# A four-layer fused kernel: last stage's products mixed into its first pass, gate folded into Wo, sorting spread over bodies

## What was changed

In the first attention the gate is multiplied into Wo once, in the preparation, and one VectorE instruction adds pP, the bias and x; ScalarE's copy `o` and GpSimd's addition go, and VectorE's transposition of v comes after one more reduction. In the second attention the first xT copy comes ahead of the constants, the sort stands behind body 1's copy of the maxima and the marks are taken one before each half of the row maxima in bodies 1, 2, 3 and N - 2. In the last stage six tiles' products (MIX) stand in the first pass, one tile's after every second tile; the masks are derived in two halves of eight tiles, the first within the first pass; the ten other tiles get their bias by an additional matmul and are masked straight from PSUM.

```diff
@@ preparation, VectorE
             dve.tensor_tensor(a0.gbo[:, :], a0.bias[:, 3:4], sh.tanh_g[:, 0:1], ALU.mult)
+            dve.wait_ge(a0.w_ready, 1)
+            dve.tensor_scalar(a0.wT[:, 3, :], a0.wT[:, 3, :], sh.tanh_g[:, 0:1], None, ALU.mult)
@@ first attention, GpSimd
-                    if past(0, 4):
-                        pool.wait_ge(added, it - 3)
...
-                    pool.tensor_tensor(xt, xt, o[:, :], ALU.add).then_inc(added, 1)
@@ first attention, PE, ahead of the K projection
-                            pe.wait_ge(out_copied, it - 2)
+                            pe.wait_ge(added, it - 2)
@@ first attention, ScalarE
-                    act.activation(o[:, :], pP[:, :], ACT.Identity, scale=sh.tanh_g[:, 0:1], bias=gbo[:, :]).then_inc(out_copied, 1)
@@ first attention, VectorE
+                largest(3)
                 if live(0):
...
                     dve.transpose(vT[:, :, :, :].rearrange("p j r d -> p (j r d)"), v[:, :]).then_inc(vT_ready, 1)
-                largest(3)
-                if live(-4):
-                    dve.wait_ge(added, it - 3)
-                    dve.bn_stats(sh.stats[:, it - 4, :], sh.x[:, it - 4, :])
+                if live(-3):
+                    t = it - 3
+                    dve.wait_ge(out_done, t + 1)
+                    dve.scalar_tensor_tensor(sh.x[:, t, :], pP[:, :], gbo[:, :], sh.x[:, t, :], ALU.add, ALU.add).then_inc(added, 1)
...
                 largest(5)
+                if live(-3):
+                    dve.wait_ge(added, it - 2)
+                    dve.bn_stats(sh.stats[:, it - 3, :], sh.x[:, it - 3, :])
@@ second attention, VectorE
             normalize(0, 0)
+            dve.wait_ge(x_turned, 1)
+            dve.tensor_copy(xT[:, :, :], pX[:, :, :]).then_inc(xT_copied, 1)
...
                     i.then_inc(max_copied, 1)
+                if isinstance(it, int) and it == 1:
+                    next_weights.sort(dve)
...
                     for b in range(BPT):
+                        if isinstance(it, int) and (1 <= it < 4 or it == N - 2):
+                            next_weights.mark_codes(dve, (2 * (it - 1) + b if it < 4 else 6 + b,))
                         for gp in range(2):
...
-                if isinstance(it, int) and it == 1:
-                    next_weights.sort(dve)
-                if isinstance(it, int) and 1 <= it < 4:
-                    next_weights.mark_codes(dve, range(3 * it - 3, min(3 * it, NU)))
@@ sort
+        st.mark(dve.memset(self.share[:, :].bitcast(F32), 1.0 / 64))
+        st.done(dve.tensor_copy(self.bias_parts[:, :], self.bias[:, :]))
+        st.mark(dve.tensor_tensor(self.bias_parts[64:P, :], self.bias[64:P, :], self.bias_parts[64:P, :], ALU.subtract))
@@ last stage, PE
+            def multiply(t):
+                if t >= MIX:
+                    pe.matmul(bank_of(t)[:, :], w_in.share[:, :], w_in.bias_parts[:, :], start=True, stop=False)
+                for n, (a, w) in enumerate(((xh, Wh), (xh, Wl), (xl, Wh))):
+                    for k in range(KD):
+                        mm = pe.matmul(bank_of(t)[:, :], a[:, t, k, :], w[:, k, :], start=(t < MIX and n == 0 and k == 0),
+                                       stop=(n == 2 and k == KD - 1))
+                mm.then_inc(product, 1)
             for t in range(N + 1):
                 if t < N:
+                    turn(t)
                 if t:
+                    distances(t - 1)
+                if t >= 4 and t % 2 == 0 and t // 2 - 2 < MIX:
+                    u = t // 2 - 2
+                    if u == 0:
+                        pe.wait_ge(w_copied, KD)
+                    if u >= 3:
+                        pe.wait_ge(product_used, u - 2)
+                    multiply(u)
+            pe.wait_ge(product_used, MIX)
+            for t in range(MIX, N):
...
+                multiply(t)
+                if n == 2:
+                    pe.wait_ge(used_ready, HALVES)
+                    for h in range(HALVES):
+                        mm = pe.matmul(pCount, sh.ones[:, :], used[:, h, :], start=(h == 0), stop=(h == HALVES - 1))
+                    mm.then_inc(counted, 1)
@@ last stage, ScalarE, in the loop over tiles
+                if t == TH + 2:
+                    deviations(0)
+                if t == TH + 4:
+                    exponentials(0)
+                    act.activation(warm[:, :], sh.eps[:, :], ACT.Sqrt)
+            deviations(1)
+            exponentials(1)
@@ last stage, VectorE, in the loop over tiles
+                if t >= 5 and t % 2 == 1 and (t - 5) // 2 < MIX:
+                    take((t - 5) // 2)
+                if t == TH + 1:
+                    centre(0)
+                if t == TH + 3:
+                    lower(0)
+                if t == TH + 5:
+                    choose(0)
             take_dots(N - 1)
+            centre(1)
+            lower(1)
+            choose(1)
...
             for t in range(N + 1):
                 if t < N:
                     mask(t)
-                if EARLY + t < N:
-                    take(EARLY + t)
                 if t:
                     finish(t - 1)
```

More of the change, by code:

```diff
@@ L436, in first_attention @@
         den, rec, yraw, yn = sb("den", [P, D]), sb("rec", [P, D]), sb("yraw", [P, D]), sb("yn", [P, D])
-        o = sb("o", [P, D])
         pP = pb("pP", [P, D])
@@ L444, in first_attention @@
             sem(n) for n in ("scored", "maxed", "lowered", "exped", "flipped", "weighed"))
-        y_copied, den_copied, inverted, normed, out_done, out_copied, added = (
-            sem(n) for n in ("y_copied", "den_copied", "inverted", "normed", "out_done", "out_copied", "added"))
+        y_copied, den_copied, inverted, normed, out_done, added = (
+            sem(n) for n in ("y_copied", "den_copied", "inverted", "normed", "out_done", "added"))
         block = c.enter_context(nc.Block())
@@ L480, in body @@
                         pool.tensor_tensor(VM[rows, a, :, :, 0, n, :], vT[rows, :, :, :], ones, ALU.mult).then_inc(spread, 1)
[L481 to L485, removed]
-                    pool.tensor_tensor(xt, xt, o[:, :], ALU.add).then_inc(added, 1)
-            over_tiles(pool, body, 0, 3)
+            over_tiles(pool, body, 0, 0)
         @block.tensor
@@ L737, in body @@
                     flip(it, 2)
-            over_tiles(dve, body, 0, 4, reach=2)
+            over_tiles(dve, body, 0, 3, reach=2)
 def first_ffn(nc, io, sh, next_weights):
@@ L1376, in body @@
                                              sh.x[:, t, :], ALU.mult, ALU.add).then_inc(added, 1)
-                if live(0):
+                if live(0) and past(0, 1):
                     dve.wait_ge(x_turned, it + 1)
@@ L1452 @@
 NU = C // CG
-VAR_STEPS = 5
 RING = 7
-EARLY = 4
+MIX = 6
+HALVES = 2
+TH = N // HALVES
 class SecondFfnWeights:
@@ L1463, in __init__ @@
         sem = lambda n: c.enter_context(nc.semaphore("f1_" + n))
-        self.books_in = sb("books_in", [P, NU, SUB])
+        self.books_in = sh.f0w[:, NU * D:NU * (D + SUB)].rearrange("p (u n) -> p u n", u=NU)
         self.codes, self.cents = sh.f0w[:, 0:NU * D].bitcast(I32).rearrange("p (u n) -> p u n", u=NU), sb("cents", [P, NU, NCL], I32)
         self.bias, self.lnw = sb("bias", [P, D]), sb("lnw", [P, NCL])
-        self.books, self.bh, self.bl = sb("books", [P, NU, P]), sb("bh", [P, NU, P], F32R), sb("bl", [P, NU, P], F32R)
+        self.books = sh.f0w[:, (MIX + 7) * D:(MIX + 9) * D].rearrange("p (u n) -> p u n", u=NU)
+        self.bh, self.bl = sb("bh", [P, NU, P], F32R), sb("bl", [P, NU, P], F32R)
         self.code_id, self.code_idf = sb("code_id", [P, 1], I32), sb("code_idf", [P, 1])
+        self.share, self.bias_parts = sb("share", [P, P], F32R), sb("bias_parts", [P, D], F32R)
         self.hot, self.hotc = sb("hot", [P, NU, D], F32R), sb("hotc", [P, NU, NCL])
@@ L1521, in second_ffn @@
         free = lambda at, n: sh.f0w[:, at * D:(at + n) * D]
-        y, ym, xn = (free(at, n).rearrange("p (b n) -> p b n", b=n) for at, n in ((0, RING), (RING, 2), (RING + 2, 2)))
-        xT = free(RING + 4, 2).rearrange("p (b k n) -> p b k n", b=2, k=KD)
-        dots, cen, z = (free(RING + 6 + n, 1).rearrange("p (t c) -> p t c", t=N) for n in range(3))
+        y, ym, xn = (free(at, n).rearrange("p (b n) -> p b n", b=n) for at, n in ((0, MIX), (MIX, 2), (MIX + 2, 2)))
+        xT = free(MIX + 4, 2).rearrange("p (b k n) -> p b k n", b=2, k=KD)
+        dots, cen, z = (free(MIX + 6 + n, 1).rearrange("p (t c) -> p t c", t=N) for n in range(3))
         (mean, var, std, rs, rs2, top, total, kept, keep_t) = (sb(n, [P, N]) for n in ("mean", "var", "std", "rs", "rs2", "top", "total", "kept", "keep_t"))
         t1, t2, warm = sb("t1", [P, N]), sb("t2", [P, N]), sb("warm", [P, 1])
-        used, keep_c = sb("used", [P, NCL]), sb("keep_c", [P, NCL])
+        used, keep_c = sb("used", [P, HALVES, NCL]), sb("keep_c", [P, NCL])
         banks = [pb(f"bank{n}", [P, D]) for n in range(8)]
         pW, pX, pDot = banks[0:2], banks[3:5], banks[5:7]
```

(119 more changed lines are left out.)

## The computation

```python
x = x + tanh(g_xattn[0]) * L0_xattn(layernorm(x), ctx, ...)   # windowed attention over 512 positions, 8 heads, window 16
x = x + tanh(g_ffn[0])   * L0_ffn(layernorm(x), ...)          # int4 / int8 / ternary feed-forward
x = x + tanh(g_xattn[1]) * L1_xattn(layernorm(x), ctx, ...)   # 32 query heads, 8 key heads of 16
x = x + tanh(g_ffn[1])   * L1_ffn(layernorm(x), ...)

def L1_ffn(x, codebooks, bias, ln_weight, codes, centroids):   # the last stage
    cw = expand(centroids, codebooks)                          # 32 centroids of 512
    dots = x2 @ cw.T
    dots = (dots - mean(dots)) * rsqrt(var(dots) + 1e-5) * ln_weight
    m = softmax(dots) > 0.5                                    # rows x 32 clusters
    qmask, cmask = any(m, axis=-1), any(m, axis=0)             # rows kept; clusters used by any row
    kmask = repeat(cmask, 16)
    y = x2 @ expand(codes, codebooks).T + bias                 # 2048 x 512 x 512
    return y * (qmask[:, None] & kmask[None, :])
```

## Where the time went without the edit

| What | Value |
|---|---|
| Median of 3 runs | 955.0 us (954.97 to 955.7) |
| Profiled execution, time / span | 955.83 us / 954.1 us |
| Busy share of the span: PE, DVE, ACT, POOL | 85%, 75%, 62%, 14% |
| First attention, 300 to 360 us: sum of DVE's groups | 49.9 us of 60 |
| Same stretch: ACT's output copy (L644) / POOL's addition (L486), mean | 777 ns / 1,269 ns |
| Second attention: marks at the ends of bodies 2 and 3 (L1508) | 1.27 us, 0.87 us |
| Same: DVE's wait for the score rows in body 2 | 1.18 us, 1.09 us |
| Last stage, granted PE clock in the slices from 858 to 906 us | 0.6 |
| Last stage: last product ends / last addition to x ends | 943.83 us / 950.98 us |

### One profiled run, no edit

One profiled execution on the slowest core, in us unless ns is written; L12 is line 12 of the kernel. 1 busy time (PEld: TensorE's weight loads), 2 busy tenths in 40 slices (PEclk: granted clock), 3 DMA queues, 4 the chain that ended last, 5 costly groups with the idle time before them and its releaser, 6 DMA issues. The chain is left out here.

```text
span 954.1 us, 17697 instructions
## 1 busy us (share of the span) xinstructions
PE 808.7 (85%) x6404; PEld 597.5 (63%) x6404; DVE 718.8 (75%) x1372; ACT 595.1 (62%) x1145; POOL 129.3 (14%) x137
## 2 busy tenths in 40 slices
PE   0368999999999996299999667999999999959995
PEld 0246767666666764155656256777777777638984
DVE  6467678777778778689998667778788887845577
ACT  0865678887878776588888424575666657534300
POOL 5013423432342242000000010000000000000000
PEclk9968999999999998599999868999999999976698
DMA  8600000000000000330000060000000000000013
GB/s 304 252 12 12 12 24 12 12 11 22 11 11 11 12 2 1 89 48 1 0 0 0 1 131 23 12 12 23 11 22 11 16 17 1 1 1 1 1 53 123
DMA packets 20143, 31.44 MB, mean 33 GB/s; under 512 B 5185, under 2 KB 6337, under 8 KB 20097
## 3 DMA queue, kind: packets, MB, share of 16 engines
q1 hardware_dynamic: 19600, 30.76, 10.7%
q10 hardware_dynamic: 336, 0.07, 0.0%
q0 software_dynamic: 160, 0.00, 0.0%
HBM read 26.63 MB, written 4.19 MB: 32 GB/s over the span
## 5 line engine op out<-in xcount | busy, mean ns | idle before, releaser
L678 DVE TENSOR_REDUCE a_nmax<-a_pM 128x8 fp32r<-128x384 f32 x128 | 70.2, 549 | 75.4 <-PE a_pM L501 73.1
L499 PE MATMUL a_pM<-a_KM,a_QD 128*128 128x192 f32 x512 | 116.1, 350 | 1.8 <-PEq L89 1.1
L480 POOL TENSOR_TENSOR a_VM<-a_vT,ones 32x544 f32<-32x544 f32 x64 | 87.1, 1361 | 182.1 <-DVE a_vT L717 178.5
L524 PEld LDWEIGHTS a_pY<-a_ET,a_VM 128*64 128x64 f32 x2176 | 73.7, 140 | 47.0 <-issue 38.2
L499 PEld LDWEIGHTS a_pM<-a_KM,a_QD 128*128 128x128 f32 x512 | 83.9, 193 | 16.3 <-issue 10.0
L575 ACT ACTIVATE a_E<-a_pM 128x384 f32<-128x384 f32 x128 | 62.7, 491 | 43.9 <-PE a_pM L508 42.9
L524 PE MATMUL a_pY<-a_ET,a_VM 128*64 128x48 f32 (+2 forms) x2176 | 86.6, 227 | 0.6 <-ACT a_yraw L600 0.6
L686 DVE STREAM_TRANSPOSE a_ET<-a_E 128x1024 f32<-128x1024 f32 x64 | 78.2, 1223 | 0.0
L1195 PE MATMUL a_pX<-a_xT,a_wq 128*128 128x128 f32 x512 | 69.9, 293 | 8.8 <-DVE a_xT L1379 8.8
L1195 PEld LDWEIGHTS a_pX<-a_xT,a_wq 128*128 128x128 f32 x512 | 64.0, 203 | 13.2 <-DVE a_xT L1379 10.3
L1435 DVE TENSOR_REDUCE a_nmax<-a_pM 128x8 f32<-128x512 f32 x64 | 41.2, 686 | 31.6 <-PE a_pM L1199 31.6
(11 more groups left out here) (312 smaller groups left out, 1810.0 us busy)
## 6 DMA issues: line engine op xcount, KB each, us to landing
a_ctx<-in_ctx SPq DMA_DIRECT2D x32, 256.0 KB
x<-in_x SPq DMA_DIRECT2D x4, 1024.0 KB, 9.5
out<-x SPq DMA_DIRECT2D x16, 256.0 KB, 2.0
w_raw_down<-in_L_ffn_w_down SPq DMA_DIRECT2D x4, 688.0 KB, 13.9
w_raw_gate<-in_L_ffn_w_gate SPq DMA_DIRECT2D x1, 2560.0 KB, 19.0
w_raw_up<-in_L_ffn_w_up SPq DMA_DIRECT2D x1, 2560.0 KB, 17.3
f0w<-in_L_ffn_codes SPq DMA_DIRECT2D x4, 512.0 KB, 8.8
a_wq_in<-in_L_xattn_Wq SPq DMA_DIRECT2D x1, 1024.0 KB, 5.8
```

The source lines that it names most:

```text
L480: pool.tensor_tensor(VM[rows, a, :, :, 0, n, :], vT[rows, :, :, :], ones, ALU.mult).then_inc(spread, 1)
L499: pe.matmul(p[:, i, :, :], QD[:, a, t, :, :].rearrange("p n t -> p (n t)"), KM[:, a, :, TB * t:TB * t + W0], start=(i == 0), stop=False, s ...
L524: mm = pe.matmul(pY[a][r // 2][rows, lo:hi], VM[:, a, j, r, :, :, :].rearrange("p e n d -> p (e n d)"), ET[:, r, at:at + hi - lo], start=( ...
L678: dve.tensor_reduce(nmax[:, m, :], pM[m % NBM][:, :, :, :].rearrange("p i r c -> p (i r) c"), AX.X, ALU.max, negate=True).then_inc(maxed, 1)
```

## Expected

TensorE, or what it waits for, was taken to set the pace in all three stages; 955 - 7 (first attention) - 9 (second attention) - 4 (last stage) = 935 us, range 924 to 946.

## Measured

New time over old: 0.969, so faster.

The changed kernel takes 925.31 us (924.1 to 926.92) against 954.99 us for the kernel before: 0.969 of its time, with an interval of 0.968 to 0.970. That is 29.7 us less, where 20 us had been forecast.

| Stretch | Before | After | Difference | Forecast |
|---|---|---|---|---|
| start to second attention | 549.4 us | 540.5 us | -8.8 us | -7 us |
| second attention | 304.1 us | 293.5 us | -10.6 us | -9 us |
| last stage to end of span | 100.6 us | 91.2 us | -9.5 us | -4 us |

A forecast was written before the change was run, and what follows sets the result against it.

The forecast's parts named there:

- the K projection's wait goes: First attention: TensorE's wait for ScalarE's output copy, about 0.6 us a tile, vanishes over 13 tiles or so; about -7 us.
- sort and marks leave the path: Second attention: sort and three marks, 4.7 us on the path, move into VectorE's idle gaps; with the earlier copy about -9 us.
- The first tile's earlier copy: Second attention: the copy at 556.18 behind the constants can come some 5 us earlier; counted as 3 us.
- moving products moves work, and only the tail is saved: Last stage: TensorE never waits, ten bias matmuls add 2.3 us, shorter tail gains; net -3, with denser work's clock -4 us.
- The tail: Last stage: VectorE works 7.1 us after the last product and should then need about 2 us.
- a small bonus: Last stage: denser work may also lift the first pass's 0.6 clock, taking the net from -3 to -4 us.
- 72 products at the low clock: Last stage, slower case: clock stays at 0.6, mixed products take about 0.45 us instead of 0.228, +16 us; slower overall 0.06.
- stalls by the half masks: Last stage, same slower case: VectorE's half masks stall the first pass by another 8 us, ending at about 960 us.

## Looking back

### Why the forecast pointed the right way, and why its sum was 10 us short

The change makes the kernel 29.7 us faster, and this comes from three places of like size: with the first attention put back alone the kernel took 936.0 us, with the second attention put back 935.4 us, with the last stage put back 934.6 us, against 925.3 us for the change. The measured time lies inside the range that was given (924 to 946 us), but only 1.3 us above its lower end; the sum was 935 us. That the range held is in part luck, as the last stage's term was less than half of what it measured.

- *First attention: the K projection's wait goes, -7 us.* The mechanism was right. The projection had waited twelve times in this stage, 7.4 us in all, and after the change it never waits; VectorE's new addition (0.72 us) found its place. The twelve full tiles went from 18.80 to 18.07 us and gained 8.8 us, a little more than the waits. Two things were missed. The last three tiles, where the pipeline runs empty, took 29.7 us instead of 27.4 and gave 2.3 us back; the cause of that stays open. The other is the first tile: there PE ran at half its clock from 83 to 89 us before and does not after. These stretches (columns: stretch, length, busy time and records of PE, PEld, DVE, ACT and POOL, PE clock, share of DMA, GB/s) are of the kernel before, and then of the kernel after:

```profile
83.00:89.00 6.00, 6.00 (x15) 4.11 (x15) 2.94 (x4) 3.79 (x7) 0.17 (x1) 0.50 0.01 5
```

```profile
83.00:89.00 6.00, 4.80 (x22) 3.16 (x22) 4.40 (x6) 4.26 (x8) 1.61 (x2) 1.00 0.11 44
```

  It brought 1.6 us. PE had waited for VectorE's row maxima just ahead of it, 2.27 us before and 1.67 us after, as the tile's VectorE work stands in another order now. That the shorter wait kept the clock up was not tried by itself. All three traces with the old first attention show the half clock there and none of the four with the new one does, but in one of the three it lasted only half as long, behind a wait of 2.53 us, and cost 0.4 us.
- *Second attention: sort and marks leave the path, -9 us.* Right in place and nearly in size. The sort went into a gap of 5.13 us and filled it; from the second body's V to the third's it is 6.4 us less, where 4.7 us had been counted for the sort and three marks. The first tile's earlier copy brought 2.8 us (3 had been counted). With the old order alone put back the kernel was 10.1 us slower, of which the sort's three new bias operations, on the path there, are 1.2 us.
- *Last stage: moving products moves work, and only the tail is saved, -4 us.* This is the term that was mis-sized: it measured -9.5 us. The tail came as forecast: after the last product VectorE needs 2.0 us (920.1 to 922.1), where it needed 7.1. But PE no longer sets the end: from the count of the used clusters on (899.00 us) VectorE masks and adds sixteen tiles without a pause, 1.46 us each, so by this trace a faster second pass alone would gain nothing more. The pure second pass took 30.3 us, near the 13 x 0.228 us a tile that ten tiles give (29.6). The pass was wrong. With 72 products at 0.228 us it would have taken 32.3 + 16.4 = 48.7 us; it took 42.9 us, 5.8 us less. The first 48 products behind the pass, which had started at the low clock, took 12.52 us before, where 48 x 0.228 gives 10.9: another 1.6 us. The forecast had read the times of the transpositions and distances (2.46 us a tile) as fixed and named the clock only as a small bonus; its 0.6 was the mean of whole slices, and the pass itself had 0.52. But they were the times of a halved clock: the mixed pass has 1.00 in most of it, and a tile takes 1.3 us there. With the products behind the pass, and all else of the change kept, the clock of the pass was 0.50 and the kernel took 935.4 us: mixing is worth 10.1 us, and without it nothing measurable is left of the stage's gain. PE was idle equally long in both passes (2.0 us) and busy 11.6 us longer without the mixing. With 72 unread products added to the pass of the old kernel, 19.3 us of PE's time, that kernel took only 4.9 us more. The main cause of the last stage's gain is therefore the granted clock, not the shorter tail. By the Trainium skill, page TensorE: Matmul & The Clock Gate, section on the HAM clock gate, "the default state is throttled, and activity releases the throttle"; the traces here agree in that the clock rose with the first dense products, from 0.53 between 847 and 856 us to 1.00. Being busy was not enough for it: before the change PE had work in 32.34 of 32.40 us of this pass, and the clock stayed at 0.52.
- *What was feared: 72 products at the low clock (+16 us) and stalls by the half masks (+8 us).* The first group of twelve ran slowly (5.02 us instead of 2.83) and so did most of the fifth (876.3 to 880.6 us); the other four kept 2.83 to 2.86 us. The stalls came, but small: PE waited 1.7 us in all for ScalarE's rounded tile (three times), and the clock fell once behind such a wait, between 872 and 880 us. These lines of the timeline after show it:

```profile
872.74 1.28 ACT L1628 ACT_TABLE_LOAD   x1
...
875.26 1.26 PE L1573 MATMUL f_bank<-f_cT,f0w 128*128 128x32 f32 x8 [0.95 <-ACT f_xh L1643]
...
876.33 2.05 PE L1581 MATMUL f_bank<-f_Wh,f_xh 128*128 128x512 f32 x4
```

  A table load of 1.28 us stands ahead of ScalarE's copies, PE waits 0.95 us, and the next four products take 2.05 us where the others take 1.17. Such a wait alone does not bring the clock down. With the second attention's old order put back, PE waited 0.95 us behind the same table load, and the clock stayed at 1.00 from 882 to 890 us:

```profile
885.50 1.08 PE L1573 MATMUL f_bank<-f_cT,f0w 128*128 128x32 f32 x8 [0.95 <-ACT f_xh L1643]
886.41 1.17 PE L1581 MATMUL f_bank<-f_Wh,f_xh 128*128 128x512 f32 x4
```

  What else decides it stays open. The Trainium skill, page ScalarE: Activation LUTs, section What ACT_TABLE_LOAD costs, gives about 1283 ns for the load; the trace agrees with 1.28 us.

### What to carry to other kernels

Before work on PE is counted as moved and not removed, look at the granted clock of both stretches: a row's time at half clock is not a property of the row. Dense products laid between sparse ones can cost far less than their own time (here 19.3 us of them cost 4.9 us), so in this kernel a pass of small matmuls was the place for dense work that was ready. And work off the main path belongs in the gaps that the waits of the profile show: a sort of 4.9 us in a gap of 5.13 us left the distance of the two bodies as it was (13.99 and 13.95 us), while at the end of a body the sort and three marks, 4.7 us long, cost 6.4 us.

### What the runs showed of the hardware

- A TensorE that is busy in nearly every moment can stay at half its clock. In the first pass before, with transpositions and matmuls of 32 columns, it had work in 32.34 of 32.40 us and was granted 0.52; with twelve products of 512 columns after every second tile it was granted 1.00.
- At the two levels a group of eight distance matmuls took 1.55 us and 0.81 to 0.97 us, four transpositions 0.91 and 0.44 to 0.47 us, twelve products 5.02 and 2.83 us.
- The clock fell once more in the mixed pass, right after a wait of 0.95 us, to 0.79 over 8 us, and came back with the next products. In another run the same wait of 0.95 us at the same place left it at 1.00, so the wait by itself does not settle it.
